# Softmax maxima carried in spare rows of the query tile, strided causal masks, and the last feed-forward chunk moved behind the spread of the next keys

### What is the reference?

```python
def _L1_xattn_ref(q, latent_kv, Wq, Wkv_expand, Wout):
    # B, S, H, NH, L = 4, 256, 256, 16, 64; HD = 16
    qp = q @ Wq.T
    k, v = jnp.split(latent_kv @ Wkv_expand.T, 2, axis=-1)
    ...
    scores = jnp.einsum('bhqd,bhkd->bhqk', qh, kh) * inv_sqrt_d
    scores = jnp.where(causal, scores, jnp.finfo(scores.dtype).min)
    attn = jax.nn.softmax(scores, axis=-1)
    out = jnp.einsum('bhqk,bhkd->bhqd', attn, vh)
    ...
    return out @ Wout.T

def _L1_ffn_ref(x, ...):
    # 8 experts, 2 of them per token, H = 128; the shared one has 256
    scores = xf @ gate_w.T
    ew, ei = jax.lax.top_k(scores, TOP_K)
    ew = jax.nn.softmax(ew, axis=-1)
    x1 = jax.nn.silu(jnp.einsum('td,ehd->teh', xf, w_gate))
    x3 = jnp.einsum('td,ehd->teh', xf, w_up)
    expert_out = jnp.einsum('teh,edh->ted', x1 * x3, w_down)
    ...
    shared = jax.nn.silu(xf @ sh_gate.T) * (xf @ sh_up.T) @ sh_down.T
    return (routed + sgate * shared).reshape(Bb, Tt, Cc)

x = x + jnp.tanh(g_xattn[1]) * _L1_xattn_ref(_layernorm(x, axis=-1), ctx_512, ...)
x = x + jnp.tanh(g_ffn[1]) * _L1_ffn_ref(_layernorm(x, axis=-1), ...)
```

### What was edited?

Four things are edited in the second layer.

- The maxima no longer enter through a selecting matmul. They are split, transposed and copied in two halves (units 0 to 3, units 4 to 7), and SyncE moves each half by four DMAs into two of the zero rows of the query tile QS; the key tile KS has ones there, added as ScalarE's bias in the copy.
- The causal masks of two diagonal blocks are added by one matmul with a strided output instead of two.
- The last feed-forward chunk, `fill(9)`, and `down(f, 9)` move behind the output projection and the spread of the next keys; the next keys' projection and their split move ahead of it.
- The feed-forward sum starts from X3, with the gate's scalar folded into the token weights, and is stored from FA; the closing pass into OUT is gone.

The selecting tile SEL, its setup copy and the zeroing of MT are gone too. The diff, without the constants and the tile sizes:

```diff
@@ -249,7 +249,7 @@
         psK = PS[:, 0:4, :].rearrange("p b (g n) -> p (b g) n", g=2)
         psQ = psK
         ps1 = PS[:, 0:4, :].rearrange("p (s h) c -> p s h c", s=2)
-        psM = PS[0:2 * NH, 0, 0:N]
+        psM = PS[0:NH, 4, :].rearrange("p (i n) -> p i n", i=2)
         ps2 = PS[:, 0:3, :]
         psO = PS[:, 3:5, :].rearrange("p b (g n) -> p (b g) n", g=2)
         psOT = PS[:, 0:2, :].rearrange("p t (h c) -> p t h c", h=NH)
@@ -373,9 +373,26 @@
                     for s in range(2):
                         sp.wait_ge(S["o_done"], (i * 2 + s - 1) * TT)
                         sp.dma_start(WE[:, s, :], wexp[ds(i * (2 * P) + s * P, P), :]).then_inc(w_loaded[s], 16)
-            with sp.Fori(0, B) as b:
-                sp.wait_ge(S["e_out"], b + 1)
-                sp.dma_start(out[ds(b * N, N), :].rearrange("(t p) d -> p t d", p=P), OUT[:, :, :]).then_inc(S["stored"], 16)
+
+
+            def maxima_rows(b):
+                for i in range(2):
+                    sp.wait_ge(S["e_mt"], b * 2 + i + 1)
+                    us = slice(i * UNITS // 2, (i + 1) * UNITS // 2)
+                    for j in range(2):
+                        for a in range(2):
+                            row, src = j * HS + 3 * HD + a, (a * 2 + j) * (UNITS // 2)
+                            sp.dma_start(QS[row:row + 1, us, j, :].bitcast(F32), MT[src:src + UNITS // 2, i, :].bitcast(F32)).then_inc(S[f"e_rows{i}"], 16)
+
+            def store(b):
+                sp.wait_ge(S["e_acc"], (b + 1) * NF)
+                sp.dma_start(out[ds(b * N, N), :].rearrange("(t p) d -> p t d", p=P), FA[:, :, :]).then_inc(S["stored"], 16)
+
+            maxima_rows(0)
+            with sp.Fori(0, B - 1) as f:
+                maxima_rows(f + 1)
+                store(f)
+            store(B - 1)
             sp.wait_ge(S["stored"], 16 * B)
 
         @block.gpsimd
@@ -644,6 +661,18 @@
                 if c:
                     down(f, c - 1)
 
+            def diagonal(dst):
+
+                return dst.rearrange("p (i n) -> p i n", n=P)[:, 0:3:2, :]
+
+            def flip_maxima(b, i):
+                pe.wait_ge(S["e_nm"], b * 2 + i + 1)
+                pe.wait_ge(S["e_mt"], b * 2 + i)
+                for t in range(BT):
+                    last = nc.tensor.transpose(psM[:, i, t * P:(t + 1) * P],
+                                               NMP[:, i, t, :, :, :].rearrange("p a j u -> p (a j u)").bitcast(F32), ident)
+                last.then_inc(S["e_flipmax"], 1)
+
             def turn(b, f, ahead):
 
 
@@ -680,21 +709,18 @@
                         pe.wait_ge(S["e_max"], b * UNITS + u - 1)
                     for j in range(2):
                         for t in range(BT):
-                            dst = ps1[:, u % 2, j, t * P:t * P + (t + 1) * P]
-                            mm(dst, QS[:, u, j, t * P:(t + 1) * P], KS[:, u, 0:(t + 1) * P], start=True, stop=False)
-                            last = mm(dst[:, t * P:(t + 1) * P], identb, mask_qk, start=False, stop=True)
+                            mm(ps1[:, u % 2, j, t * P:t * P + (t + 1) * P], QS[:, u, j, t * P:(t + 1) * P], KS[:, u, 0:(t + 1) * P],
+                               start=(t == 0), stop=False)
+                    for j in range(2):
+                        last = mm(diagonal(ps1[:, u % 2, j, :]), identb, masks_qk, start=False, stop=True)
                     last.then_inc(S["e_s1"], 1)
                     if u in (2, 5):
                         fill(4 + u // 3)
+                    if u == 5:
+                        flip_maxima(b, 0)
                 fill(6)
-
-                pe.wait_ge(S["e_nm"], b + 1)
-                for t in range(BT):
-                    last = nc.tensor.transpose(psM[:, t * P:(t + 1) * P],
-                                               NMP[:, t, :, :].rearrange("p a h -> p (a h)").bitcast(F32), ident)
-                last.then_inc(S["e_flipmax"], 1)
+                flip_maxima(b, 1)
                 fill(7)
-                pe.wait_ge(S["e_mt"], b + 1)
 
 
                 def average(g):
@@ -707,14 +733,14 @@
                     last.then_inc(S["e_av"], 1)
 
                 for h in range(NH):
+                    if h % (NH // 2) == 0:
+                        pe.wait_ge(S[f"e_rows{h // (NH // 2)}"], (b + 1) * 64)
                     if h >= 3:
                         pe.wait_ge(S["e_exp"], b * NH + h - 2)
                     dst, u, j = ps2[:, h % 3, :], h // 2, h % 2
-                    mm(dst[:, 0:N + P], SEL[:, h, :], MT[:, :], start=True, stop=False)
-                    mm(dst[:, 0:P], identb, mask_kq, start=False, stop=False)
-                    mm(dst[:, N:N + P], identb, mask_kq, start=False, stop=False)
-                    mm(dst[:, 0:N], KS[:, u, 0:P], QS[:, u, j, :], start=False, stop=False)
-                    mm(dst[:, N:N + P], KS[:, u, P:N], QS[:, u, j, P:N], start=False, stop=True).then_inc(S["e_s2"], 1)
+                    mm(dst[:, 0:N], KS[:, u, 0:P], QS[:, u, j, :], start=True, stop=False)
+                    mm(dst[:, N:N + P], KS[:, u, P:N], QS[:, u, j, P:N], start=False, stop=False)
+                    mm(diagonal(dst), identb, masks_kq, start=False, stop=True).then_inc(S["e_s2"], 1)
                     if h >= GH and h % GH == 1:
                         average(h // GH - 1)
                 average(HG - 1)
@@ -725,14 +751,13 @@
                     for g in range(HG):
                         last = nc.tensor.transpose(PS[:, t, g * P:(g + 1) * P], OS[:, g, t * P:(t + 1) * P], ident)
                 last.then_inc(S["e_ot"], 1)
-                fill(9)
+                if ahead:
+                    keys(b + 1)
                 pe.wait_ge(S["e_ont"], (b + 1) * BT)
                 for k in range(KC):
                     for t in range(BT):
                         last = nc.tensor.transpose(psNT[:, k, t * P:(t + 1) * P], ONT[:, t, k * P:(k + 1) * P], ident)
                 last.then_inc(S["e_nt"], 1)
-                if f is not None:
-                    down(f, NF - 1)
                 pe.wait_ge(S["e_on"], b + 1)
                 for t in range(BT):
                     for k in range(KC):
@@ -740,16 +765,18 @@
                 last.then_inc(S["e_y"], 1)
 
                 if ahead:
-                    keys(b + 1)
                     pe.wait_ge(S["e_x3"], b + 1)
                     values(b + 1)
                     spread_keys(b + 1)
                     pe.wait_ge(S["e_va"], b + 2)
+                fill(9)
                 pe.wait_ge(S["e_xn3"], b + 1)
                 for k in range(KC):
                     for t in range(BT):
                         last = nc.tensor.transpose(psX3[:, k, t * P:(t + 1) * P], XN3[:, t, k * P:(k + 1) * P], ident)
                 last.then_inc(S["e_flip3"], 1)
+                if f is not None:
+                    down(f, NF - 1)
                 pe.wait_ge(S["e_xt3"], b + 1)
                 for t in range(BT):
                     for k in range(KC):
@@ -867,22 +894,27 @@
             act.wait_ge(S["general_done"], 1)
             A.copy(SPREAD[:, :, :, :], SPREADB[:, :, :, :]).then_inc(S["e_spread"], 1)
 
-            def keys_values(b):
-
+            def high_keys(b):
                 act.wait_ge(S["e_k"], b + 1)
                 A.copy(KP[:, 0, :, :], psKc).then_inc(S["e_hi_k"], 1)
+
+            def values(b):
                 act.wait_ge(S["e_v"], b + 1)
                 A.copy(VA[:, :, :, 0:HD], psV.rearrange("p t (h c) -> p t h c", h=NH)).then_inc(S["e_va"], 1)
 
             def spread_keys(b):
                 act.wait_ge(S["e_k_spread"], b + 1)
-                A.copy(KS[:, :, :], psK).then_inc(S["e_ks"], 1)
+                A.activation(KS[:, :, :], psK, ACT.Identity, bias=one_rows).then_inc(S["e_ks"], 1)
 
             def chunk(f, c):
                 act.wait_ge(S["e_gu"], f * NF + c + 1)
                 if c >= 2:
                     act.wait_ge(S["e_h"], f * NF + c - 1)
                 A.activation(SG1[:, c % 2, :], psGU[:, c % 2, 0, :], ACT.Silu).then_inc(S["e_silu"], 1)
+
+            def copy_maxima(b, i):
+                act.wait_ge(S["e_flipmax"], b * 2 + i + 1)
+                A.copy(MT[:, i, :], psM[:, i, :]).then_inc(S["e_mt"], 1)
 
             def turn(b, f, ahead):
 
@@ -903,11 +935,11 @@
                 for j in range(2):
                     r, g = slice(j * HS, (j + 1) * HS), slice(0, UNITS // 2)
                     A.copy(QS[r, g, j, :], psQ[r, g, :]).then_inc(S["e_qs"], 1)
-                for c in range(3, 7):
+                for c in range(3, 6):
                     fill(c)
-                act.wait_ge(S["e_flipmax"], b + 1)
-                A.copy(MT[0:2 * NH, 0:N], psM)
-                A.copy(MT[0:2 * NH, N:], psM[:, P:N]).then_inc(S["e_mt"], 1)
+                copy_maxima(b, 0)
+                fill(6)
+                copy_maxima(b, 1)
                 fill(7)
                 if f is None:
                     act.wait_ge(S["e_wl"], 2)
@@ -920,12 +952,14 @@
```

(103 more changed lines are left out.)

### What did one profiled run look like?

The page is one execution under the profiler, slowest core; times in us unless marked ns, Lnnn a source line. Parts: engine busy times, 40 slices in busy tenths (PEclk is TensorE's granted clock), DMA queues, the critical chain, the costliest instruction groups (busy, mean ns, idle before and its releaser), DMA issues.

```text
span 592.5 us, 9520 instructions
## 1 busy us (share of the span) xinstructions
PE 440.6 (74%) x2922; PEld 374.3 (63%) x2922; DVE 347.1 (59%) x1027; ACT 189.4 (32%) x378; POOL 146.9 (25%) x154
## 2 busy tenths in 40 slices
PE   5056544303999999997037877999799997999596
PEld 3044333203998889986027656887688876887495
DVE  2978876495444444443367824677747775761654
ACT  3212210101333333434611334316352546235221
POOL 1306776773000000002775270003700000000000
PEclk9975565555999999998657587999979998999789
DMA  7997222275799999994332130001400000000000
GB/s 261 429 414 290 86 98 89 89 283 170 230 303 322 322 311 333 374 400 158 98 89 72 27 98 19 1 1 38 116 9 0 0 0 19 1 0 2 18 0 19
DMA packets 36439, 82.78 MB, mean 140 GB/s; under 512 B 5873, under 2 KB 15921, under 8 KB 34609
## 3 DMA queue, kind: packets, MB, share of 16 engines
q1 hardware_dynamic: 22544, 55.64, 26.7%
q0 software_dynamic: 6144, 16.79, 8.8%
q10 hardware_dynamic: 7712, 9.90, 4.6%
HBM read 50.38 MB, written 31.92 MB: 139 GB/s over the span
## 4 chain that ended last, share of the span: by engine, by line
PE 63%; DVE 14%; issue 10%; POOL 6%; ACT 4%; DMA 3%; SPq 0%; POOLq 0%; DVEq 0%; ACTq 0%
PE PS L538 11%; PE PS L548 7%; POOL slots_in L415 6%; PE PS L627 6%; PE PS L640 4%; PE PS L642 3%; PE PS L641 3%; PE PS L525 3%; PE PS L713 3%; PE PS L684 3%; PE PS L705 2%; PE PS L716 2%; PE PS L601 2%; DVE WORK L1015 2%; DVE TOP L1011 2%
## 5 line engine op out<-in xcount | busy, mean ns | idle before, releaser
L425 POOL DMA_INDIRECT GB<-slots_out,IDXG x64 | 69.1, 1079 | 217.4 <-SPq L365 137.7
L538 PE MATMUL PS<-XTE,WR 128*128 128x128 f32 (+2 forms) x512 | 79.5, 299 | 0.0
L415 POOL DMA_INDIRECT slots_in<-XNA,IDX x64 | 64.9, 1014 | 32.7 <-issue 27.7
L538 PEld LDWEIGHTS PS<-XTE,WR 128*128 128x128 f32 x512 | 70.3, 193 | 0.2
L1200 DVE TENSOR_TENSOR HE<-SGE,PS 128x128 f32<-128x128 f32 (+2 forms) x64 | 20.0, 312 | 67.1 <-ACT SGE L836 63.6
L548 PE MATMUL PS<-WR,HE 128*80 128x256 f32 (+2 forms) x198 | 53.4, 380 | 0.3 <-DVE HE L1200 0.3
L640 PE MATMUL PS<-XH,WGH 128*128 128x256 f32 x160 | 52.8, 330 | 0.3 <-DVE XL L1395 0.3
L827 ACT COPY XTE<-PS 128x256 f32<-128x256 f32 (+2 forms) x64 | 26.3, 410 | 70.1 <-PE PS L525 69.4
L642 PE MATMUL PS<-XH,WGL 128*128 128x256 f32 x160 | 48.0, 300 | 0.0
L641 PE MATMUL PS<-XL,WGH 128*128 128x256 f32 x160 | 48.0, 300 | 0.0
L525 PE MATMUL PS<-CF,XE 80*128 80x80 f32 (+2 forms) x198 | 28.3, 254 | 25.8 <-DMA XE<-slots_in 25.7
(11 more groups left out here) (233 smaller groups left out, 929.4 us busy)
## 6 DMA issues: line engine op xcount, KB each, us to landing
WR<-in_wexp SPq DMA_DIRECT2D x64, 384.0 KB, 5.0
slots_in<-GB SPq DMA_DIRECT2D x12, 1024.0 KB, 18.4
XE<-slots_in SPq DMA_DIRECT2D x24, 160.0 KB, 4.4
slots_out<-OE ACTq DMA_DIRECT2D x24, 160.0 KB, 4.2
XE<-slots_in SPq DMA_DIRECT2D x29, 128.0 KB, 4.6
slots_out<-OE ACTq DMA_DIRECT2D x29, 128.0 KB, 4.7
WGU<-in_wgu SPq DMA_DIRECT2D x1, 2560.0 KB, 23.5
XE<-slots_in SPq DMA_DIRECT2D x11, 192.0 KB, 3.6
```

Source lines behind the costliest of these rows:

```text
L415: pool.indirect_dma_start(out=xs, out_offset=bass.IndirectOffsetOnAxis(ap=IDX[:, t, j:j + 1], axis=0), in_=XNA[:, t, :], in_offset=None, b ...
L425: pool.indirect_dma_start(out=GB[:, t % BT, j, :], out_offset=None, in_=ys, in_offset=bass.IndirectOffsetOnAxis(ap=IDXG[:, t, j:j + 1], ax ...
L538: last = mm(psGE[place % 2][:, a, 0:cap(place)], W13[:, k, a, :], XTE[:, place % 2, k, 0:cap(place)], start=(k == 0), stop=(k == KC - 1))
```

### How fast was the old version?

| what | value |
|---|---|
| measured time, median of 3 | 595.39 us |
| profiled execution, its own time | 594.26 us |
| its span in the profile | 592.5 us |
| mean granted TensorE clock | 0.840 |
| TensorE busy | 440.6 us (74%) |
| VectorE busy | 347.1 us (59%) |
| ScalarE busy | 189.4 us (32%) |
| GpSimd busy | 146.9 us (25%) |
| TensorE's share of the chain that ended last | 63% |

### Faster or slower?

Run time went down by 1.3%.

The changed kernel takes 587.89 us, the median of 10 runs (581.86 to 590.14); the kernel before takes 594.59 us in the 10 runs beside it (591.36 to 598.19). The ratio is 0.9869, with a 95% interval of 0.9829 to 0.991: faster by 6.7 us, or 1.3%, where 21 us were forecast.

The account below looks back on a forecast made before the run. TensorE was taken to lead the four turns, except where VectorE or ScalarE makes it wait. Savings of 5.5, 4.7, 4.7 and 5.3 us by turn and 0.8 at the end, about 21 us, gave 574.5 us, range 568 to 582.

Parts of the forecast that it names:

- TensorE leads the chain, except where VectorE or ScalarE makes it wait: All four turns of the second layer: TensorE sets their length except in those waits; the savings booked there made about 21 us.
- the tail's term of 1.9 us a turn: End of each turn: waits of 0.62 and 1.75 us filled, pass into OUT gone; 2.5 us in the fourth, about 1.3 first.
- its rival: Before the second pass: late or queued row DMAs idle TensorE 6 us or more, its clock falls; about 598 us, slower 0.03.
- Second pass: Four-head groups without selecting matmul and one of two mask matmuls a head: 3.28 to 2.4 us, saving about 2.6 a turn.
- First pass: Pass that finds the maxima, paced by VectorE: merged masks give about 0.5 us, second split and transposition cost 0.3 us.
- First turn: First of the four turns, at a lower clock: 5.5 us saved, some 4.5 in the second pass, about 1.3 in the tail.
- The strongest way to the other side: Row DMAs late every turn or queued behind gathers; TensorE stands 6 us or more before the second pass; about 598 us, 0.03.

### Why was the prediction wrong?

**The main cause.** The forecast was 574.5 us, 21 us less than before; the kernel took 587.89 us, 6.7 us less. Most of the missing 14 us went to two places, both ahead of the attention's output projection or in it.

First, in the second and third turn VectorE's combination and norm of the next batch's expert rows run beside the second score pass and end about 20 us after the last maximum, in either kernel. The exponentials' stretch became 2.8 us shorter and the attention output hardly came earlier: 22.4 us after the last maximum before, 22.1 after. With six of the eight additions left out of the combination it came after 19.3 us and the changed kernel took 579.86 us; the same cut left the kernel before at 594.83 us, unchanged.

Second, the last feed-forward chunk had stood between the two transpositions of the attention output. With it moved away TensorE did little there, its granted clock fell from 1.00 to 0.50, and the projection took 3.7 us instead of 1.9, in the fourth turn too (3.6 us). VectorE's wait is not needed for that: with the combination cut the waits were only 0.73 and 0.68 us and the projection still took 3.58 us. With matmuls that nobody reads placed in the wait it took 1.99 us, the second and third turn became 2.0 and 2.3 us shorter, and the kernel took 583.06 us.

With both edits the kernel took 576.38 us, 17.4 less than the kernel before beside it, so together they gave back 11.5 of the missing 14 us. It does not show that the forecast savings were all there: part of these 17.4 us is a higher clock than the kernel before had (mean 1.00 against 0.94 from the second turn on).

**The step that failed** is "TensorE leads the chain, except where VectorE or ScalarE makes it wait", used for a pass that was about to get shorter. It was true of the kernel before. The rows that speak against it afterwards were in its trace: VectorE went from 466.14, where the combination starts, to 483.96, where the attention output is done, with no gap but the 0.2 us between additions that build on each other, while TensorE's transposition that reads this output started at 484.40, 0.4 us later. The slack under TensorE's second pass was 0.4 us; 2.6 us a turn were booked as if it were unlimited. A second step failed beside it: the tail's term of 1.9 us a turn filled two waits with the last chunk and put the clock of the matmuls that the chunk left behind at nothing. The forecast let the clock fall only in its rival, by late row DMAs. The turn without a combination, the fourth, is the one where the shorter pass came through: from the last maximum to the attention output 22.4 us before, 19.3 after.

**By turns,** from the traces: forecast 5.5, 4.7, 4.7 and 6.1 us (the fourth with the end); measured 3.9, 1.5, -0.9 and 3.5.

**Second pass.** 2.6 us a turn were forecast from a group of four heads falling from 3.28 to 2.4 us. It fell to 2.44 us, and the exponentials' stretch from 11.8 to 9.0 us. The size was right; it reached the attention output in full in the fourth turn alone.

**First pass.** 0.5 us forecast from the merged masks, less 0.3 for the second split and transposition; TensorE's stretch of it, with what stands within, went from 12.7 to 12.2 us in the third turn, and the way from the last maximum to the first exponential from 4.6 to 4.4 us. Right in size.

**Tail.** 1.9 us a turn were forecast from filling two waits with the last feed-forward chunk and from dropping the closing pass. The wait of 1.75 us before the norm's transposition is gone in the third turn, as forecast; TensorE now waits 0.9 us for the residual X3 ahead of the next values and 0.95 us for VectorE's sum of chunk 8. From the attention output to the start of the next turn's first chunk (when VectorE has the low part XL of its input ready) the third turn took 13.6 us before, 14.5 after, and 12.2 with the clock held up by the unread matmuls. So the tail's edits are worth about 1.3 us there, and the fallen clock turned them into a loss of 0.9. With the old order of the tail put back the stretch took 13.2 us, the two turns 64.7 and 63.9 us and the kernel 585.98 us: in this kernel moving the chunk brought nothing that can be measured. Between the two transpositions the chunk had kept the projection at full clock: with it there the projection took 1.89 us, even with waits of 2.17 and 0.55 us ahead of it. In the fourth turn 2.5 us were forecast; the wait for the norm fell from 4.9 to 2.6 us, the projection grew by 1.7, and the stretch stayed the same (12.5 us before, 12.6 after).

**First turn.** 5.5 us forecast, 3.9 measured, and the nearness is luck. The forecast's own terms, 4.5 for the second pass, 0.2 for the first and 1.3 for the tail, add up to 6.0. From the last maximum to the attention output the gain was 2.0 us (21.9 to 19.9), and the tail lost 1.6 (15.2 to 16.8). What made up for it stands ahead of the last maximum, where 2.6 us were gained at a granted clock of 0.80 against 0.63 before. In the tail TensorE was at half clock (0.58 on average, 0.72 before), so the norm ended at 359.99 but its transposition stood on TensorE behind the spread of the next keys, and the copy that follows it on ScalarE behind the copy of the keys. The chain that ended last, changed kernel:

```profile
357.95 3.73 PE PS L618 x16
...
361.69 1.97 ACT KS L907
363.66 0.48 ACT XB L964
```

From the norm's end to XL took 5.5 us there, against 2.8 before.

**The strongest way to the other side** was that the DMAs which carry the maxima into the query tile land late. They did not matter: TensorE waited 0.6 us for them, once, in the first turn, which has no filling. GpSimd's gathers did not hold them up in the others.

**What stays open.** The clock fell with the combination cut, after waits of 0.73 and 0.68 us, and not with the tail's old order, after 2.17 and 0.55 us. So a wait's length alone doesn't decide; which work of TensorE counts was not tried. Of the 14 us some 3 are not given back by the two edits; 1.6 of them are the first turn's shortfall. How much of the 17.4 us with both edits is clock that the kernel before had lost as well is open too: it would take the unread matmuls in the kernel before.

### What carries over to other kernels?

Before booking a shortened stage, walk down every other engine through the same stretch and note when each delivers what the next stage needs; the smallest slack caps the gain, and an engine at 59% busy overall can have 0.4 us of slack just there. Equal times before, with and without the parallel work (here the third turn and the fourth), show that it does not limit yet, not how much room it has. When a change moves work on TensorE out of a stretch with waits, price the matmuls behind that stretch at half clock as well. And before comparing two traces turn by turn, compare their granted clocks over the same work: here two turns of one kernel, with the same code, lay 2 us apart at 0.94 and 0.98.

### What did the runs show of the hardware that was not expected?

With the combination cut, waits of only 0.73 and 0.68 us around four transpositions were followed by eight projection matmuls at a granted clock of 0.54, which took 3.58 us. With ten matmuls that nobody reads added in the same stretch of the second and third turn, and 18 in the fourth, the granted clock stayed at 1.00 from 368.9 to 573.0 us, and the projection took 1.99 us. Twenty-six extra matmuls in a wait, 3.32 us of TensorE's time, shortened a turn by about 2 us. Thirty-two small DMAs of rows between two tiles, in four turns, made TensorE wait 0.6 us in all.
